# Moving ScalarE's pieces, projecting dt in float32r from stacked high and low rows, and four buffers for the gate products

### What does this kernel compute?

```python
xn = layernorm(x)                                # input of both branches
# state-space branch (it normalizes once more, with ln_g and ln_b: xn2)
xp, z = split(xn2 @ in_proj_w.T)
xc = silu(causal_conv(xp, conv_w, 4 taps) + conv_b)
dt, Bm, Cm = split(xc @ x_proj_w.T)              # 8, 16 and 16 columns
dt = softplus(dt @ dt_proj_w.T + dt_proj_b)
h[t] = exp(dt[t] * A) * h[t-1] + dt[t] * xc[t] * Bm[t]     # 16 states per channel
y = (sum over states of h * Cm + xc * D) * silu(z)
m = gelu(y @ out_proj_w.T)
g = m @ glu_w.T + glu_b
ssm = g[:, :128] * sigmoid(g[:, 128:]) + xn
# expert branch
gates = top4(sigmoid(xn @ expert_sel.T))         # zero elsewhere
moe = sum over experts of (relu(xn @ keys[e]) * gates[e]) @ values[e]
out = x's normalized residual terms + ssm + moe
```

### Which lines change?

It does four things. The tables of places are new, and ScalarE's table now has a place for every piece of its own. The stack that the x projection writes has 64 rows in place of 96: rows 0 to 31 are B's 16 rows and dt's 8 twice, rows 32 to 63 the same again, and C's 16 rows stand behind. ScalarE rounds the 64 rows into `bc2`, VectorE replaces the second half by what the rounding left, and dt's projection reads all 64 rows in float32r, with the weights' high part, low part, and high part against them; before, it read 8 rows in float32 that ScalarE had copied. The gate products `hg` have four buffers in place of two.

```diff
-    STACK = 3 * BC
+    PART = N + 2 * R
+    STACK = 2 * PART
-    AT = {"yT": 5, "m": 10, "glu": 31, "fin": 34, "xT": 7, "logits": 19, "conv0": 13, "conv1": 16, "xdbl": 22,
-          "dt": 25, "z0": 40, "z1": 43, "gT": 28}
-    AT_ACT = {"xn": 4, "moe": 5, "exp": 28, "round": 29, "ln": 34, "residual": 40}
-    AT_DVE = {"yz": 4, "glu": 33, "fin": 36, "stats": 1, "xT": 10, "gates": 22, "xc0": 16, "xc1": 19, "bc": 26,
-              "z0": 41, "z1": 46, "dt": 44}
-    AT_POOL = {"norm": 1, "chosen": 24, "rest": 32, "sum": 36}
+    AT = {"yT": 5, "m": 8, "glu": 35, "fin": 37, "xT": 7, "logits": 17, "conv0": 13, "conv1": 16, "xdbl": 20,
+          "dt": 25, "z0": 34, "z1": 39, "gT": 28}
+    AT_ACT = {"yT": 5, "m": 12, "glu": 35, "xT": 7, "logits": 17, "conv0": 15, "conv1": 16, "xdbl": 21,
+          "dt": 25, "z0": 34, "z1": 39, "gT": 29, "xn": 4, "moe": 5, "exp": 28, "round": 29, "ln": 38,
+          "residual": 41}
+    AT_DVE = {"yz": 4, "glu": 37, "fin": 39, "stats": 3, "xT": 10, "gates": 22, "xc0": 16, "xc1": 21, "bc": 24,
+          "z0": 36, "z1": 41, "dt": 41}
+    AT_POOL = {"norm": 1, "chosen": 20, "rest": 31, "sum": 39}
-        dtw_t = sb("dtw_t", [P, H, P])
-        xp_t = sb("xp_t", [P, H, STACK + R])
+        dtw_t = sb("dtw_t", [STACK, H, P], f32r)
+        xp_t = sb("xp_t", [P, H, STACK + N])
-        hg = sb("hg", [P, 2, L])
+        hg = sb("hg", [P, 4, L])
...
-                    pool.wait_ge(moe_done, n - 2)
-                nc.gpsimd.tensor_tensor(hg[:, i % 2], relu_s[:, i % 4], Gs[:, i // 2 % 2, i % 2],
+                    pool.wait_ge(moe_done, n - 4)
+                nc.gpsimd.tensor_tensor(hg[:, i % 4], relu_s[:, i % 4], Gs[:, i // 2 % 2, i % 2],
...
-                to_sbuf(rows[2 * BC:STACK + R], ps[2 * BC:STACK + R, RING + k]).then_inc(dtr_ready, 1)
+                to_sbuf(crow, ps[STACK:STACK + N, RING + k]).then_inc(crow_ready, 1)
...
-                    if at == AT["yT"]:
+                    if at == AT_ACT["yT"]:
                         back_yT(stage, s)
...
-                nc.vector.tensor_tensor(bc2[BC:2 * BC, s.par], ps[BC:2 * BC, RING + k], bc2[BC:2 * BC, s.par],
+                nc.vector.tensor_tensor(bc2[PART:, s.par], ps[PART:STACK, RING + k], bc2[PART:, s.par],
                                         ALU.subtract).then_inc(emptied[k], 1)
...
-                    last = nc.tensor.matmul(ps[0:STACK + R, RING + k], xp_t[:, hh], xc[:, hh], start=(hh == 0),
+                    last = nc.tensor.matmul(ps[0:STACK + N, RING + k], xp_t[:, hh], xc[:, hh], start=(hh == 0),
...
-                pe.wait_ge(dtr_ready, s.b + 1)
+                wait_emptied(pe, stage, now, "xdbl")
                 for hh in range(H):
                     k = take(stage, now, f"dt{hh}")
-                    nc.tensor.matmul(ps[:, RING + k], dtw_t[STACK:STACK + R, hh], dtr,
+                    nc.tensor.matmul(ps[:, RING + k], dtw_t[:, hh], bc2[:, s.par],
                                      start=True, stop=True).then_inc(filled[k], 1)
```

More of the change, by code:

```diff
@@ L51, in mamba_moe @@
     BC = 2 * N
-    STACK = 3 * BC
+    PART = N + 2 * R
+    STACK = 2 * PART
     PAIRS = E * F // P
-    assert PAIRS == N and STACK == 3 * E and T * P == L and L == 512
-    AT = {"yT": 5, "m": 10, "glu": 31, "fin": 34, "xT": 7, "logits": 19, "conv0": 13, "conv1": 16, "xdbl": 22,
-          "dt": 25, "z0": 40, "z1": 43, "gT": 28}
-    AT_ACT = {"xn": 4, "moe": 5, "exp": 28, "round": 29, "ln": 34, "residual": 40}
-    AT_DVE = {"yz": 4, "glu": 33, "fin": 36, "stats": 1, "xT": 10, "gates": 22, "xc0": 16, "xc1": 19, "bc": 26,
-              "z0": 41, "z1": 46, "dt": 44}
-    AT_POOL = {"norm": 1, "chosen": 24, "rest": 32, "sum": 36}
+    assert PAIRS == N and PART == BC and R + N < PART and T * P == L and L == 512
+    AT = {"yT": 5, "m": 8, "glu": 35, "fin": 37, "xT": 7, "logits": 17, "conv0": 13, "conv1": 16, "xdbl": 20,
[6 more added lines that the diff above has]
+    AT_POOL = {"norm": 1, "chosen": 20, "rest": 31, "sum": 39}
     JOBS = {"yT": ["yT0", "yT1"], "m": ["m"], "glu": ["g1", "g0"], "fin": ["fin0", "fin1"], "xT": ["xnT", "xn2T"],
@@ L122, in mamba_moe @@
         win_tap = hC[:, 3].rearrange("p h (k d) -> p (h k) d", d=D)
-        dtw_pad = relu_s[:, 2, 0:H * (STACK + R)].rearrange("p (h c) -> p h c", h=H)
+        dtw_pad = relu_s[:, 2, 0:H * STACK].rearrange("p (h c) -> p h c", h=H)
         conv_t = sb("conv_t", [P, 2, TAPS, H, P], f32r)
@@ L166, in mamba_moe @@
         rows = sb("rows", [P, L])
-        crow, dtr = rows[STACK - N:STACK], rows[STACK:STACK + R]
+        crow = rows[STACK:STACK + N]
         dexp = sb("dexp", [P, H, L])
@@ L211, in mamba_moe @@
         mv_ready, rstd_ready, xn_ready, xres_ready = sem("mv_ready"), sem("rstd_ready"), sem("xn_ready"), sem("xres_ready")
-        gtop_ready, conv_ready, hi_ready, dtr_ready = sem("gtop_ready"), sem("conv_ready"), sem("hi_ready"), sem("dtr_ready")
+        gtop_ready, conv_ready, hi_ready, crow_ready = sem("gtop_ready"), sem("conv_ready"), sem("hi_ready"), sem("crow_ready")
         xn2T_full = sem("xn2T_full")
@@ L278, in store_c @@
             def store_c(s):
-                sp.wait_ge(dtr_ready, s.b + 1)
+                sp.wait_ge(crow_ready, s.b + 1)
                 sp.dma_start(c_dram[s.par], crow).then_inc(c_stored, 16)
@@ L422, in body @@
                     if i >= GATE_LAG:
-                        gate(stage, s, i - GATE_LAG, n - GATE_LAG, reused=stage != "first" or i >= GATE_LAG + 2)
+                        gate(stage, s, i - GATE_LAG, n - GATE_LAG, reused=stage != "first" or i >= GATE_LAG + 4)
                     elif stage != "first":
@@ L573, in _ @@
             to_sbuf(gw_t[:], ps[:, 5, 0:2 * P].rearrange("p (h m) -> p h m", h=2))
-            to_sbuf(dtw_t[STACK:STACK + R], ps[STACK:STACK + R, 5, 2 * P:4 * P].rearrange("p (h m) -> p h m", h=H))
+            to_sbuf(dtw_t[:], ps[0:STACK, 5, 2 * P:4 * P].rearrange("p (h m) -> p h m", h=H))
             act.wait_ge(prep_pe, 5)
             xp_ps = ps[:, 6, 0:H * (R + BC)].rearrange("p (h c) -> p h c", h=H)
-            for k in range(3):
-                to_sbuf(xp_t[:, :, k * BC:(k + 1) * BC], xp_ps[:, :, R:R + BC])
-            to_sbuf(xp_t[:, :, STACK:STACK + R], xp_ps[:, :, 0:R])
+            for k in range(2):
+                to_sbuf(xp_t[:, :, k * PART:k * PART + N], xp_ps[:, :, R:R + N])
+                for at in (k * PART + N, k * PART + N + R):
+                    to_sbuf(xp_t[:, :, at:at + R], xp_ps[:, :, 0:R])
+            to_sbuf(xp_t[:, :, STACK:STACK + N], xp_ps[:, :, R + N:R + BC])
             to_sbuf(sel_t[:, 0], ps[:, 6, P:P + E]).then_inc(split_hi, 1)
@@ L608, in pieces @@
                         back_moe(before(s))
-                    if at == AT["yT"]:
+                    if at == AT_ACT["yT"]:
                         back_yT(stage, s)
-                    if at == AT["m"]:
+                    if at == AT_ACT["m"]:
                         back_gelu(stage, s)
-                    if at == AT["glu"]:
+                    if at == AT_ACT["glu"]:
                         back_glu(stage, s)
@@ L617, in pieces @@
                         front_xn(after(s))
-                    if at == AT["xT"]:
+                    if at == AT_ACT["xT"]:
                         front_xT(stage, s, after(s))
-                    if at == AT["logits"]:
+                    if at == AT_ACT["logits"]:
                         front_logits(stage, s)
                     for part in range(CONVS):
-                        if at == AT[f"conv{part}"]:
+                        if at == AT_ACT[f"conv{part}"]:
                             front_conv(stage, s, part)
-                    if at == AT["xdbl"]:
+                    if at == AT_ACT["xdbl"]:
                         front_xdbl(stage, s, after(s))
-                    if at == AT["dt"]:
+                    if at == AT_ACT["dt"]:
                         front_dt(stage, s)
@@ L639, in pieces @@
                     for part in range(2):
-                        if at == AT[f"z{part}"]:
+                        if at == AT_ACT[f"z{part}"]:
                             front_z(stage, s, part)
-                    if at == AT["gT"]:
+                    if at == AT_ACT["gT"]:
                         front_gT(stage, s, after(s))
@@ L725, in front_bc @@
                 dve.wait_ge(hi_ready, s.b + 1)
-                dve.wait_ge(dtr_ready, s.b + 1)
+                dve.wait_ge(crow_ready, s.b + 1)
                 k, _ = ring(stage, now, "xdbl")
-                nc.vector.tensor_tensor(bc2[BC:2 * BC, s.par], ps[BC:2 * BC, RING + k], bc2[BC:2 * BC, s.par],
+                nc.vector.tensor_tensor(bc2[PART:, s.par], ps[PART:STACK, RING + k], bc2[PART:, s.par],
                                         ALU.subtract).then_inc(emptied[k], 1)
@@ L790, in _ @@
             dve.wait_ge(w_in, 16 * LOADS)
-            nc.vector.tensor_copy(dtw_pad[:, :, STACK:], dtw[:]).then_inc(pads_ready, 1)
```

(9 more changed lines are left out.)

### What did one profiled run look like?

The page is one execution under the profiler, slowest core; times in us unless marked ns, Lnnn a source line. Parts: engine busy times, 40 slices in busy tenths (PEclk is TensorE's granted clock), DMA queues, the critical chain, the costliest instruction groups (busy, mean ns, idle before and its releaser), DMA issues.

```text
span 1402.9 us, 18302 instructions
## 1 busy us (share of the span) xinstructions
PE 1160.4 (83%) x5331; PEld 786.5 (56%) x5331; DVE 1093.4 (78%) x1100; ACT 906.8 (65%) x1468; POOL 1056.3 (75%) x713
## 2 busy tenths in 40 slices
PE   5487988879898897988879888797988979888786
PEld 4364655556565564655556565565745646555554
DVE  4588868698687977868688686987869778696995
ACT  4656766566667656776666766666766567766563
POOL 1578778687787877778778786867878777787795
PEclk9699989899899999989899998999989999899999
DMA  3334234334333423333333333333324343333341
GB/s 93 91 93 130 92 107 121 93 105 121 107 95 100 123 92 122 103 99 115 104 108 102 111 105 93 116 110 107 107 83 127 91 119 108 101 112 107 98 150 45
DMA packets 78327, 147.45 MB, mean 105 GB/s; under 512 B 9466, under 2 KB 27842, under 8 KB 78274
## 3 DMA queue, kind: packets, MB, share of 16 engines
q1 hardware_dynamic: 78274, 146.92, 35.3%
HBM read 141.12 MB, written 5.77 MB: 105 GB/s over the span
## 4 chain that ended last, share of the span: by engine, by line
PE 38%; DVE 27%; issue 14%; ACT 11%; DVEq 6%; ACTq 2%; POOL 1%; DMA 0%; POOLq 0%; SPq 0%
DVE h L861 16%; PE ps L876 9%; PE ps L916 7%; PE ps L1006 6%; PE ps L889 5%; DVE ps L852 5%; DVEq L736 4%; PE ps L1015 3%; PE ps L947 3%; DVE ps L855 3%; ACT relu_s L656 2%; ACT dA L598 2%; PE ps L963 2%; PE ps L970 2%; ACT xres L466 2%
## 5 line engine op out<-in xcount | busy, mean ns | idle before, releaser
L438 POOL TENSOR_TENSOR hC<-h,Cs 128x1024 f32<-128x1024 f32 x256 | 607.7, 2374 | 188.1 <-DVE h L861 143.6
L861 DVE TENSOR_TENSOR_SCAN h<-dA,ps 128x1024 f32<-128x1024 f32 x256 | 584.5, 2283 | 23.0 <-ACT dA L598 3.0
L598 ACT ACTIVATE dA<-dt,a_neg 128x511 f32<-128x511 f32 x512 | 340.6, 715 | 133.8 <-DVE h L861 88.1
L390 POOL TENSOR_TENSOR hg<-relu_s,Gs 128x512 f32<-128x512 f32 x256 | 327.4, 1279 | 86.3 <-PE ps L1006 83.4
L876 PEld LDWEIGHTS ps<-ident,hC 128*128 128x128 f32 x2062 | 261.2, 150 | 77.0 <-issue 51.0
L876 PE MATMUL ps<-ident,hC 128*128 128x128 f32 x2062 | 291.4, 288 | 11.2 <-DVE hC L772 7.0
L1006 PE MATMUL ps<-hg,val_sb 128*128 128x512 f32 x512 | 298.9, 669 | 0.0
L1015 PE MATMUL ps<-bc,pick_b 96*128 96x512 f32 x256 | 186.7, 729 | 135.4 <-DVE h L861 133.8
L889 PE MATMUL ps<-xnT,key_t 128*128 128x512 f32 x768 | 259.4, 449 | 0.0
L656 ACT ACTIVATE relu_s<-ps 128x512 f32<-128x512 f32 x256 | 151.6, 592 | 166.7 <-PE ps L889 166.4
L1015 PEld LDWEIGHTS ps<-bc,pick_b 96*128 96x128 f32 x256 | 53.1, 207 | 272.0 <-DVE h L861 243.1
(11 more groups left out here) (113 smaller groups left out, 1174.7 us busy)
## 6 DMA issues: line engine op xcount, KB each, us to landing
Cs<-c_rows SPq DMA_DIRECT2D x128, 512.0 KB, 3.7
Gs<-g_rows SPq DMA_DIRECT2D x256, 256.0 KB, 4.1
xt<-in_L_attn_x_dram SPq DMA_DIRECT2D x16, 256.0 KB, 3.8
out_dram<-outb SPq DMA_DIRECT2D x16, 256.0 KB, 3.8
g_rows<-gT SPq DMA_DIRECT2D x16, 64.0 KB, 1.6
c_rows<-rows SPq DMA_DIRECT2D x16, 32.0 KB, 1.6
hC<-in_L_attn_in_proj_w_dram SPq DMA_DIRECT2D x1, 256.0 KB, 3.0
hC<-n_L_attn_out_proj_w_dram SPq DMA_DIRECT2D x1, 128.0 KB
```

The source lines that it names most:

```text
L390: nc.gpsimd.tensor_tensor(hg[:, i % 2], relu_s[:, i % 4], Gs[:, i // 2 % 2, i % 2], ALU.mult).then_inc(hg_ready, 1)
L438: nc.gpsimd.tensor_tensor(hC[:, i % 4], h[:, i % 2], c_row, ALU.mult).then_inc(hc_ready, 1)
L598: last = nc.scalar.activation(dA[:, i % 2, hh, 1:L], dt[:, s.par, hh, 1:L], ACT.Exp, scale=a_neg[:, hh, i:i + 1])
L861: nc.vector.tensor_tensor_scan(h[:, i % 2].rearrange("p h t -> p (h t)"), dA[:, i % 2].rearrange("p h t -> p (h t)"), ps[:, low:low + 2].r ...
```

### What were the times without the change?

| What | Value |
|---|---|
| Time, median of 3 runs | 1405.47 us (1404.55 to 1410.39) |
| The profiled execution | 1404.63 us, its span 1402.9 us |
| Granted TensorE clock | 0.92 |
| TensorE busy | 1160.4 us (83%) |
| VectorE busy | 1093.4 us (78%) |
| GpSimd busy | 1056.3 us (75%) |
| ScalarE busy | 906.8 us (65%) |
| Chain that ended last | PE 38%, DVE 27%, issue 14%, ACT 11%, DVEq 6% |

### What happened to the run time?

Change in run time: -6.7%.

The changed kernel takes 1312.54 us (median of 4 runs, 1311.05 to 1313.74) against 1406.63 us before, a ratio of 0.9328 with a 95% interval of 0.9304 to 0.9352: 94 us less. The profiled execution took 1311.65 us, its span is 1309.8 us, and the granted TensorE clock is 0.945. VectorE is now busy 85% of the span and TensorE 88%; TensorE's busy time is all but unchanged (1158.9 us against 1160.4), though dt's matmuls became much cheaper.

What follows compares the result with a forecast made beforehand. The prediction took hand-overs between engines, not one full engine, as the bound. It summed 8.9 us for each of 15 sequences to 134 us, kept about 60%, 85 us, and forecast 1320 us, range 1270 to 1380.

Steps and rivals of the forecast that it cites:

- Moving the gated unit: Gated product on VectorE: its wait for ScalarE falls from 7.6 to 1.5 us, saving 6 us per sequence.
- the 134 us: Whole sequence loop: the gated unit, dt and xc savings together, 8.9 us for each of 15 sequences.
- dt's four passes in float32: dt's projection on TensorE: 3.44 us falls to 0.47 with two passes, 2.97 us less of TensorE on the chain.
- the prediction's 1.6 us a sequence: VectorE's share of the 2.97 us that dt's projection saves TensorE on the chain.
- The later places of xc: VectorE's xc products, waiting 2.9 us each for ScalarE: later places should save 1.3 us per sequence.
- waits for the B spread: VectorE's multiply waiting for TensorE: little TensorE slack returns part of 134 us; about 60%, 85 us, is kept.
- The gate products' four buffers: GpSimd's gate products: most of 83.4 us of waiting ends, but with 1% of the chain, nothing gained by itself.
- the ring of two PSUM banks: S6 and g0 wait for later products; TensorE held 5 us longer each, 150 us, about 1421 us; slower's chance 0.08.

### Why was the forecast right in size, and wrong in its main step?

The main cause of the 94 us is a single number in VectorE's table that the prediction did not speak of: the subtraction bc, which frees the PSUM bank of the x projection, moved from behind step 8's scan (place 26) to ahead of it (24), and dt's projection waits for that bank. With this number alone changed in the kernel before, the time fell from 1407.08 to 1323.21 us (ratio 0.9391), 84 us. Before, TensorE stood idle for 2.4 us a sequence until bc had run, its granted clock was 0.72 over the stretch with this idle and 0.56 behind it, dt's matmuls took 3.44 us, ScalarE stood idle for dt for 3.5 us, and what ScalarE and TensorE owed VectorE in the next steps came late. With bc at 24 the clock stayed at 1.00 there, the same matmuls took 1.98 us, ScalarE's idle was 0.45 us, and the wait ahead of the gated product fell from 7.6 to 3.0 us though that piece had not moved. The step with dt, from one of ScalarE's relus to the next, fell from 10.2 us on average to 4.8: over 15 sequences that is 81 us by estimate, nearly all of the 84.

The prediction's direction held (0.87 on faster), and its range of 1270 to 1380 us, with 1320 us as the forecast, held the 1312.54 us. That the two lie 7 us apart is luck: the largest term of the sum did not come by its own step, and the term that carried the gain is not in the sum. Point by point:

- **Moving the gated unit (its matmuls, ScalarE's part and VectorE's product) four places back saves 6 us a sequence, 90 of the 134 us that the prediction adds up.** This step failed. The wait itself did go (7.6 to 0.8 us a sequence), but not by the move: with the gated unit's places alone moved the kernel took 1407.69 us (ratio 0.998, 0.9953 to 1.0008). The idle reappeared ahead of the scan, the silu of z and the multiply. The prediction took the engine that a wait names, ScalarE, as crowded at that place; it was late, and most of the lateness began three steps earlier, at TensorE's idle ahead of dt. Once bc was early, moving the gated unit as well gave 9 us.
- **dt's four passes in float32 cost 3.44 us, two in float32r (a float32 format in which each of dt's matmuls is a single pass here) would cost 0.47.** The mechanism holds and both sizes were off. 3.44 us was read as the price of four passes, but over 40% of it was the lower clock: 1.98 us at the full one. Two passes take 0.98 us, 0.49 each, in the trace after, and 0.70 back to back. dt in float32r alone, with its stack of 64 rows, gave 33 us against the 24 us that the prediction's 1.6 us a sequence make. The way was another too: TensorE's idle ahead of dt stayed, at 2.0 us a sequence, but in most sequences the clock no longer fell behind it, and the step with dt took 6.0 us.
- **The later places of xc, the products behind the convolution, save 1.3 us a sequence.** Not so: their wait of 2.9 us became 3.3.
- **TensorE gives part of it back in waits for the B spread, 60% stays.** The share, 94 of 134 us, came out near, the reason did not: the trace after shows no wait of the multiply for the spread. What was given back is idle ahead of the scan (1.2 to 2.7 us a sequence), dt's sum (1.20 to 2.29 us), and on TensorE the stack of 64 rows, which the prediction did not price. With it filled up to 96 rows the same change took 1285.15 us, 27 us less.
- **The gate products' four buffers bring nothing by themselves.** So it is: alone they gave 1408.80 against 1409.99 us (ratio 0.9995). GpSimd's 83 us of waiting for TensorE went, and it waited for the scan and for ScalarE instead; it was on 1% of the chain.
- **The new places could lock the ring of two PSUM banks, for 1421 us.** It did not happen: with all the new tables alone the kernel took 1298.75 us (ratio 0.9209), the best of the change's parts, and 14 us better than the whole.

How the gain splits: bc 84 us, the other places 27 us more (111 us in all), float32r and the buffers another 14 us if the stack keeps 96 rows, and 27 us lost to its 64 rows. The four parts are differences of medians from three sets of runs, each with its own times of the kernel before, and so they add up to 98 us and not to 94.

### What carries over to other kernels?

When the longest wait of one engine names another, ask first why that one was late: follow it back to the first idle stretch of the loop, here TensorE, held up by a bank that a small operation frees behind a long one. If TensorE stops there, read the granted clock of the next stretches before taking a duration as the price of an operation. The change leaves such a place: in the trace after TensorE stands idle for 4.7 us up to 593.6 us, while VectorE makes dt and the product behind it, multiplies and scans, and from 591 to 598 us the granted clock is 0.51. What this costs was not tried. And before shrinking a matmul's rows, look whether its neighbours use more: the rows saved here cost 27 us.

### What did the runs show of the hardware?

A matmul of 64 rows between matmuls of 128 delays its weight load: 0.76 us idle against 0.24 us with 96 rows, and the spread with the eight matmuls behind it takes 1.44 us of the chain against 1.12. The load itself lasts the same (0.18 and 0.19 us). The Trainium skill, "TensorEngine Tiling (Array Packing)", section "Key Properties", states that changing the tiling mode drains TensorE. The delay would fit that, but the program asks for no tiling, and no run here shows that its 64 rows change the mode.

VectorE's sum for dt, two operands from SBUF into SBUF, takes 1.20 us in the kernel before, where it starts just behind GpSimd's gate product, and 2.29 us after. The group of before, and the timeline after, where the gate product starts just ahead of the sum:

```profile
L735 DVE TENSOR_TENSOR dt<-tanh_then_log,rest_then_yz 128x1024 f32<-128x1024 f32 x9 | 10.8, 1199 | 0.0
```

```profile
664.73 1.29 POOL L393 TENSOR_TENSOR hg<-relu_s,Gs 128x512 f32<-128x512 f32 x1
664.81 2.29 DVE L740 TENSOR_TENSOR dt<-tanh_then_log,rest_then_yz 128x1024 f32<-128x1024 f32 x1 [0.19 <-POOL tanh_then_log L383]
```

The gate product ends at 666.02 us, and 1.08 us are left of the sum then, about its whole 1.20. The Trainium skill, "SBUF — State Buffer", section "SBUF: two separate sides", says that GpSimd and a VectorE operation with two SBUF inputs exclude each other for a whole instruction; the rows agree. Between 400 and 1200 us it takes 1.20 us in every run with its old place (44) and 2.29 us in every run with the new one (41), but no run moved it by itself. It is an estimate from these two durations that the meeting costs 1.1 us a sequence.
